# Four of thirty state products on VectorE, shorter statistics chains, new orders and banks in a small vision block

## The diff under test

DVE_WEIGHED names four units (0, 8, 13, 27) whose product by C VectorE makes in place of GpSimd, with semaphores of its own. Of the groups in PAIRED one, (1, 1), is taken out, so that TensorE sums all its states. The epsilon of each root is added on GpSimd, just ahead of the power, and no longer on VectorE; the mean of squares is taken by ScalarE's Square with the scale put in, and the step "second_mean" and the number DEQ2 go. The scales of both roundings are written anew (reciprocal of the maximum, then a product and a minimum), with the lower bound moved into a factor. The orders of all engines, the banks and the numbers of "warm" products are laid anew; the front has z ahead of the convolution. Two functions quantise_first and quantise_second are added on VectorE, and no order calls them.

```diff
+EPS_NORM, EPS_RMS, EPS_Q = 1e-5, 1e-6, 1e-5
+EPS_F = EPS_NORM * EPS_RMS / (1.0 + EPS_RMS)
+STEEP = 127.0 / EPS_Q
+STEEP_F = STEEP / math.sqrt(1.0 + EPS_RMS)
...
-PAIRED = {(0, 0), (0, 1), (0, 3), (1, 1), (2, 0)}
-PE_MADE = {(1, 0), (1, 1), (2, 0), (2, 1), (2, 2)}
+PAIRED = {(0, 1), (0, 3), (2, 0), (0, 0)}
+PE_MADE = {(2, 1), (2, 2), (1, 0), (1, 1), (2, 0)}
 TURNED = sorted({t for t, _ in PE_MADE})
+DVE_WEIGHED = {0, 8, 27, 13}
...
-    0: [("warm", 25, 0, 3), ("emb", 0, 0, 2), ("warm", 8, 0, 1), ("turnx", 0, 0, 3), ("xin", 0, 0, 7),
+    0: [("warm", 21, 0, 3), ("emb", 0, 0, 0), ("warm", 6, 0, 6), ("turnx", 0, 0, 0), ("xin", 0, 0, 1),
+        ("z", 0, 0, 4), ("conv", 0, 0, 5), ("conv", 0, 1, 5), ("conv", 0, 2, 5), ("conv", 0, 3, 7),
...
-        ("turn2", 0, 0, 3), ("up", 1, 0, 6), ("ffn2", 0, 0, 1), ("turn1", 2, 0, 3), ("gate", 2, 0, 3),
-        ("up", 2, 0, 0), ("warm", 11, 0, 7), ("turn2", 1, 0, 5), ("turn2", 2, 0, 4), ("ffn2", 1, 0, 3),
+        ("out", 2, 0, 0), ("turn1", 1, 0, 4), ("gate", 1, 0, 4), ("up", 1, 0, 6), ("warm", 15, 0, 7),
+        ("turn1", 2, 0, 2), ("turn2", 0, 0, 5), ("gate", 2, 0, 1), ("up", 2, 0, 4), ("warm", 14, 0, 7),
+        ("turn2", 1, 0, 4), ("ffn2", 0, 0, 1), ("warm", 3, 0, 7), ("turn2", 2, 0, 5), ("ffn2", 1, 0, 0),
...
+    1: [("make_delta", 0, 1), ("weigh_state", 0), ("weight_scales", 0), ("make_delta", 0, 2)],
...
+    9: [("weigh_state", 8), ("clamp_delta", 1, 0), ("split_bc", 1), ("make_delta", 1, 0)],
+    15: [("weigh_state", 13), ("scan_out", 0)],
...
-    28: [("scan_out", 1)],
-    len(UNITS): [("ffn_gate", 0), ("second_mean", 0), ("weigh", 0), ("out_moments", 1), ("ffn_amax", 0),
-        ("second_scales", 0), ("out_normal", 1), ("scan_out", 2), ("first_scales", 1), ("out_moments", 2),
-        ("out_normal", 2), ("first_scales", 2), ("ffn_gate", 1), ("second_mean", 1), ("ffn_amax", 1),
-        ("ffn_gate", 2), ("second_scales", 1), ("second_mean", 2), ("ffn_amax", 2), ("second_scales", 2),
-        ("final", 0), ("final", 1), ("final", 2)],
...
+    24: [("first_scales", 0)],
+    26: [("scan_out", 1)],
+    28: [("out_moments", 1)],
+    len(UNITS): [("ffn_gate", 0), ("weigh", 0), ("weigh_state", 27), ("ffn_amax", 0), ("second_scales", 0),
+        ("out_normal", 1), ("scan_out", 2), ("first_scales", 1), ("out_moments", 2), ("out_normal", 2),
+        ("first_scales", 2), ("ffn_gate", 1), ("ffn_amax", 1), ("ffn_gate", 2), ("second_scales", 1),
+        ("ffn_amax", 2), ("second_scales", 2), ("final", 0), ("final", 1), ("final", 2)],
...
+    10: [("conv_silu", 1, 0), ("weight_round", 0), ("z_silu", 0), ("z_silu", 1)],
...
-            def root(t, given, taken, var, to):
+            def root(t, given, taken, var, eps, to):
 
                 pool.wait_ge(S[given], t + 1)
+                own.then(pool.tensor_scalar(number(t, var), number(t, var), eps, None, ALU.add))
                 pool.tensor_tensor(number(t, to), number(t, var), mhalf[0:M[t]], ALU.pow).then_inc(S[taken], 1)
 
             def root_x(t):
-                root(t, "mv_ready", "rs_ready", VAR_E, RSTD)
+                root(t, "mv_ready", "rs_ready", VAR, EPS_NORM, RSTD)
 
             def root_a(t):
-                root(t, "mvA_ready", "rsA_ready", VAR_AE, RSTD_A)
+                root(t, "mvA_ready", "rsA_ready", VAR_A, EPS_NORM, RSTD_A)
 
             def root_f(t):
-                root(t, "mvF_ready", "rsF_ready", VAR_FE, RSTD_F)
+                root(t, "mvF_ready", "rsF_ready", VAR_F, EPS_F, RSTD_F)
 
             def root_2(t):
-                root(t, "ms2_ready", "rs2_ready", MSQ, RMS2)
+                root(t, "sumsq_ready", "rs2_ready", SUMSQ, EPS_RMS * FFN, RMS2)
...
-                if c == 0:
-                    freed(pool, "selC", t, i)
+                freed(pool, "selC", t, i)
                 h = ring[k % RING][:, 0:ns * M[t]]
                 pool.tensor_tensor(h, h, flat(Cs[t][:, s0:s0 + ns, :]), ALU.mult).then_inc(S["c_weighed"], 1)
-                pool.wait_ge(S["c_weighed"], k + 1)
+                pool.wait_ge(S["c_weighed"], weighed(k, False))
...
+            for name, *which in with_units(POOL_BEFORE, lambda k: [] if k in DVE_WEIGHED else [("weigh_state", k)]):
...
-                act.activation(flat(q2[t][0:M[t]]), y2[t][0:M[t]], ACT.Square, accum_out=number(t, SUMSQ)).then_inc(
+                act.activation(flat(q2[t][0:M[t]]), y2[t][0:M[t]], ACT.Square, scale=number(t, DEQ),
+                               accum_out=number(t, SUMSQ)).then_inc(
                     S["sumsq_ready"], 1)
...
-            def moments(t, src, mean, scale, eps, place):
+            def moments(t, src, mean, place, taken=None):
 
                 stats = st[t][0:M[t], 6 * place:6 * place + 6]
-                if place:
+                if taken:
+                    dve.bn_stats(stats, src).then_inc(S[taken], 1)
+                    dve.wait_ge(S[taken], t + 1)
+                else:
                     own.then(dve.bn_stats(stats, src))
-                else:
-                    dve.bn_stats(stats, src).then_inc(S["stats_taken"], 1)
-                    dve.wait_ge(S["stats_taken"], t + 1)
-                own.then(dve.bn_aggr(sm[t][0:M[t], mean:mean + 2], stats))
-                return dve.tensor_scalar(number(t, mean + 2), number(t, mean + 1), scale, eps, ALU.mult, ALU.add)
+                return dve.bn_aggr(sm[t][0:M[t], mean:mean + 2], stats)
...
+            def weigh_state(k):
+
+                t, i, c = UNITS[k]
+                s0, ns = SG[t][i]
+                dve.wait_ge(S["h_ready"], k + 1)
+                freed(dve, "selC", t, i)
+                h = ring[k % RING][:, 0:ns * M[t]]
+                dve.tensor_tensor(h, h, flat(Cs[t][:, s0:s0 + ns, :]), ALU.mult).then_inc(S["hc_weighed"], 1)
+                dve.wait_ge(S["hc_weighed"], weighed(k, True))
+                left = left_after_pairs(k)
+                if left < ns:
+                    a = h[:, 0:(ns - left) * M[t]]
+                    dve.tensor_tensor(a, a, h[:, left * M[t]:], ALU.add).then_inc(S["hC_ready"], 1)
+                else:
+                    dve.engine_nop().then_inc(S["hC_ready"], 1)
...
+            def scales(t, amax, fact, inv, quant, big, deq, n, done):
+
+                own.then(dve.reciprocal(number(t, inv), number(t, amax)))
+                dve.tensor_scalar(number(t, quant), number(t, inv), 127.0, number(t, fact), ALU.mult, ALU.min).then_inc(
+                    S[done], 1)
+                own.then(dve.tensor_scalar(number(t, big), number(t, amax), number(t, fact), 127.0, ALU.mult, ALU.max))
+                dve.tensor_scalar(number(t, deq), number(t, big), ws[0:M[t], n:n + 1], 1.0 / (127.0 * STEEP), ALU.mult,
+                                  ALU.mult).then_inc(S[done], 1)
+
             def first_scales(t):
                 dve.wait_ge(S["rsF_ready"], t + 1)
-                r, big = number(t, RSTD_F), number(t, BIG)
-                own.then(dve.tensor_scalar(big, number(t, AMAX), r, 1e-5, ALU.mult, ALU.max))
-                own.then(dve.reciprocal(number(t, INV), big))
-                dve.tensor_scalar(number(t, QUANT), number(t, INV), r, 127.0, ALU.mult, ALU.mult).then_inc(
-                    S["s1_ready"], 1)
-                d = number(t, DEQ)
-                dve.tensor_scalar(d, big, ws[0:M[t], 0:1], 1.0 / 127.0, ALU.mult, ALU.mult).then_inc(S["s1_ready"], 1)
-                dve.wait_ge(S["s1_ready"], 2 * t + 2)
-                dve.tensor_scalar(number(t, DEQ2), d, d, 1.0 / FFN, ALU.mult, ALU.mult).then_inc(S["deq2_ready"], 1)
+                own.then(dve.tensor_scalar(number(t, FACT), number(t, RSTD_F), STEEP_F, None, ALU.mult))
+                scales(t, AMAX, FACT, INV, QUANT, BIG, DEQ, 0, "s1_ready")
...
-            def second_mean(t):
-                dve.wait_ge(S["sumsq_ready"], t + 1)
-                dve.wait_ge(S["deq2_ready"], t + 1)
-                dve.tensor_scalar(number(t, MSQ), number(t, SUMSQ), number(t, DEQ2), 1e-6, ALU.mult, ALU.add).then_inc(
-                    S["ms2_ready"], 1)
-
             def second_scales(t):
                 dve.wait_ge(S["rs2_ready"], t + 1)
-                own.then(dve.tensor_scalar(number(t, FACT2), number(t, RMS2), number(t, DEQ), None, ALU.mult))
-                own.then(dve.tensor_scalar(number(t, BIG2), number(t, AMAX2), number(t, FACT2), 1e-5, ALU.mult,
-                                           ALU.max))
-                own.then(dve.reciprocal(number(t, INV2), number(t, BIG2)))
-                dve.tensor_scalar(number(t, QUANT2), number(t, INV2), number(t, FACT2), 127.0, ALU.mult,
-                                  ALU.mult).then_inc(S["s2_ready"], 1)
-                dve.tensor_scalar(number(t, LAST_DEQ), number(t, BIG2), ws[0:M[t], 1:2], 1.0 / 127.0, ALU.mult,
-                                  ALU.mult).then_inc(S["s2_ready"], 1)
+                own.then(dve.tensor_scalar(number(t, FACT2), number(t, RMS2), number(t, DEQ), math.sqrt(FFN) * STEEP,
```

(177 more changed lines are left out.)

## The computation

```python
h = patches(x) @ conv_w + conv_b + pos          # 16 tokens of 768 numbers, and one class token
n = layernorm(h)                                # hidden 192, 17 tokens an image
xi, z = split(n @ W_in)                         # 384 each
xc = silu(conv4(xi) + conv_b)
B, C = split(xc @ W_x)                          # 16 states
delta = softplus(xc @ W_dt + b_dt)
s = exp(delta * A) * s_before + delta * xc * B  # by token, channel and state
y = sum_over_states(s * C) + D * xc
h = h + layernorm((y * silu(z)) @ W_out) * gamma + beta
f = layernorm(h)
r = bitlinear(f, w_in, g_in)                    # rms norm, 8-bit rounding by the row's maximum, ternary weights
up, gate = split(r)
h = h + bitlinear(silu(gate) * up, w_out, g_out)
```

## The kernel as it stood

| what | value |
| --- | --- |
| time, median of three | 115.34 us |
| profiled execution, its own time | 115.5 us |
| its span in the trace (slowest core) | 113.7 us |
| PE busy | 101.5 us (89%) |
| DVE busy | 70.8 us (62%) |
| ACT busy | 68.8 us (60%) |
| POOL busy | 62.6 us (55%) |
| chain that ended last, by engine | PE 43%, ACT 31%, DVE 15%, issue 4%, POOL 3% |
| scans, DVE L750, x30 | 30.7 us, mean 1051 ns |
| products by C, POOL L469, x30 | 32.4 us, mean 1081 ns |
| roots, POOL L435, x12 | 7.2 us, mean 600 ns |

### Its profile

One profiled execution on the slowest core, in us unless ns is written; L12 is line 12 of the kernel. 1 busy time (PEld: TensorE's weight loads), 2 busy tenths in 40 slices (PEclk: granted clock), 3 DMA queues, 4 the chain that ended last, 5 costly groups with the idle time before them and its releaser, 6 DMA issues.

```text
span 113.7 us, 2041 instructions; the slowest of 8 cores (112.7 to 113.7 us)
## 1 busy us (share of the span) xinstructions
PE 101.5 (89%) x663; PEld 85.2 (75%) x663; DVE 70.8 (62%) x162; ACT 68.8 (60%) x177; POOL 62.6 (55%) x82
## 2 busy tenths in 40 slices
PE   6999979999999999999999699979999997728950
PEld 6998969998899999989874466864656876416930
...
GB/s 74 196 279 238 302 380 327 327 331 184 6 0 0 3 0 9 0 0 0 0 3 0 0 6 0 0 0 0 0 0 6 0 0 3 0 0 3 0 28 46
DMA packets 2480, 7.82 MB, mean 69 GB/s; under 512 B 402, under 2 KB 710, under 8 KB 2342
## 3 DMA queue, kind: packets, MB, share of 16 engines
...
## 4 chain that ended last, share of the span: by engine, by line
PE 43%; ACT 31%; DVE 15%; issue 4%; POOL 3%; DVEq 0%; ACTq 0%; POOLq 0%
ACT dec L593 21%; PE ps L853 8%; PE ps L914 7%; PE ps L869 6%; PE ps L889 4%; PE ps L926 4%; PE ps L1007 4%; PE ps L977 3%; DVE rings L750 3%; PE ps L1038 2%; ACT Cs L568 2%; POOL sm L435 2%; PE ps L865 1%; DVE st L665 1%; DVE sm L810 1%
## 5 line engine op out<-in xcount | busy, mean ns | idle before, releaser
L469 POOL TENSOR_TENSOR rings<-rings,Cs 128x408 f32<-128x408 f32 (+2 forms) x30 | 32.4, 1081 | 4.4 <-ACT Cs L568 3.1
L750 DVE TENSOR_TENSOR_SCAN rings<-dec,ps 128x408 f32<-128x408 f32 (+2 forms) x30 | 30.7, 1051 | 1.3 <-ACT dec L593 0.4
L593 ACT ACTIVATE dec<-dlt,A 128x96 f32<-128x96 f32 (+1 forms) x96 | 29.1, 401 | 0.0
L435 POOL TENSOR_TENSOR sm<-sm,mhalf 85x1 f32<-85x1 f32 (+1 forms) x12 | 7.2, 600 | 30.4 <-DVE sm L670 30.0
L977 PE MATMUL ps<-rings,ident 128*128 128x255 f32 (+3 forms) x84 | 19.2, 373 | 0.9 <-POOL rings L474 0.9
L914 PE MATMUL ps<-xinT,cw 128*128 128x96 f32 (+5 forms) x144 | 18.5, 288 | 0.1
L914 PEld LDWEIGHTS ps<-xinT,cw 128*128 128x128 f32 x144 | 18.0, 191 | 0.3 <-ACT xinT L542 0.3
L977 PEld LDWEIGHTS ps<-rings,ident 128*128 128x128 f32 x84 | 14.2, 189 | 3.7 <-POOL rings L474 1.0
L853 PE MATMUL ps<-ones 128*128 128x128 f32 x92 | 14.8, 334 | 1.1 <-POOL ones L419 1.1
L853 PEld LDWEIGHTS ps<-ones 128*128 128x128 f32 x92 | 14.6, 250 | 1.4 <-POOL ones L419 1.1
L1007 PE MATMUL ps<-cw 85*128 85x425 f32 (+1 forms) x30 | 13.0, 557 | 0.1
...
...
## 6 DMA issues: line engine op xcount, KB each, us to landing
...
```

The source lines that it names most:

```text
L435: pool.tensor_tensor(number(t, to), number(t, var), mhalf[0:M[t]], ALU.pow).then_inc(S[taken], 1)
L469: pool.tensor_tensor(h, h, flat(Cs[t][:, s0:s0 + ns, :]), ALU.mult).then_inc(S["c_weighed"], 1)
L593: last = act.activation(to, src, ACT.Exp, scale=A[:, c, s:s + 1])
L750: dve.tensor_tensor_scan(ring[k % RING][:, 0:n], flat(dec[g][:, c, TILES_OF[g].index(t), s0:s0 + ns, :]), w, 0.0, ALU.mult, ALU.add).then_ ...
```

## Timing with the edit

New time over old: 1.0348, so slower.

The changed kernel takes 119.25 us (median of five runs, 119.05 to 119.4) against 115.34 us: ratio 1.0348, 95% interval 1.0330 to 1.0366. Its profiled execution took 119.25 us too. Ratios and intervals leave out executions in which one die was over 1% longer than the other at a lower clock, or the time was over 1.5% above the kernel's fastest. The eight cores do the same work and yet differ by 5 us.

A forecast was written before the change was run, and what follows sets the result against it. The prediction saw no single bound: VectorE and GpSimd nearly full from about 58 to 88 us, then the third tile's latency chain. Gains 0.6 + 0.2 + 0.5 + 0.2 = 1.5 us, taken as 1.3, gave 114.0 us, range 112.9 to 115.2.

The forecast's parts named there:

- Fewer dummies and z ahead of the convolution bring 0.2 us in the front: Front: fewer dummy matmuls and z before the convolution should save about 0.2 us, limited by ScalarE's order.
- Fifteen dummies keep the clock up in the tail and save 0.5 us: Tail: fifteen dummy matmuls keep TensorE's clock up, so the last four FFN products run shorter, 0.5 us on the chain.
- VectorE's in-order queue, not GpSimd, sets the third tile's gated product, 0.6 us earlier.: End of the full middle stretch: VectorE's order of work, not GpSimd, would time the third tile's gated product, 0.6 us earlier.
- The tail's shorter chains bring 0.2 us, the epsilon steps are even.: Tail: second scales lose one step, 0.2 us; epsilon steps moved from VectorE to GpSimd come out about even, twice.
- The slower path that was named: VectorE's full stretch 1.2 us longer, three new GpSimd chain steps adding 0.6: about 116.2 us; chance of slower 0.15.

## Review

### Why the prediction was wrong

**The main cause.** The change laid the front and the tail so that TensorE stands idle a little longer in two places, and on most cores its granted clock then falls from 1.0 to 0.5; the time is that of the slowest of eight cores, so it pays both falls. The kernel after takes 119.25 us; with three more dummy products ahead of the first transposition 116.11 us; with five more around the last state sum besides 114.01 us, 1.2% faster than the kernel before (115.34 us). The two falls thus cost 5.24 us, and what is left of the change gained 1.3. A part of that is the clock again: the kernel before falls at 100 to 103 us, and the kernel with both places filled, in the profiled execution, not before 110. That filling the idle times keeps the clock up is shown (a mean of 0.992 or more on every core of four executions, where five cores of the kernel after have 0.942); how much idle time it takes, and why some cores hold, is not.

**"Fewer dummies and z ahead of the convolution bring 0.2 us in the front": the step that failed.** Where the clock holds the direction is right: on a core that never fell the convolution starts at 17.33 us, on one of the kernel before whose first dummies went to full pace at the same time (about 7.2 us) at 17.46, 0.13 us gained. But the cut from eight dummies to six, with a statistics chain 0.1 us longer, raised the idle time ahead of the first transposition from 0.23 to 0.81 us, with 0.52 us more right after it. The granted clock, at 1.0 until then, fell to 0.5 at 14.6 to 15.8 us on six of eight cores in the profiled execution. On a core that fell, z, input product and convolution took 14.38 us, on one that did not 11.09. I counted the dummies as work saved and did not ask what they keep up.

**"Fifteen dummies keep the clock up in the tail and save 0.5 us": the second failing step.** They stand behind the place where the clock falls: ahead of them TensorE idles 0.53 us before the last state sum and 0.98 us before the output product (before the change: none and 0.84 us). On a core that fell there, at 97.3 us, the thirty matmuls of the dummies took 4.89 us and not 3.51, and the third tile's transposition, its data ready at 103.77 us, started at 106.00. With six dummies in place of fifteen (nine dummies ahead of the first transposition in both) the time went from 116.11 to 114.84 us. The kernel before falls later, at 100.2 to 102.8 us, and its eleven dummies there stand ahead of the second tile's transposition, off the chain that ends last.

**"VectorE's in-order queue, not GpSimd, sets the third tile's gated product, 0.6 us earlier."** The direction held and the size was too small: on a core that never fell 1.28 us earlier (94.10 against 95.38), 0.13 of it from the front. The attribution was half wrong. VectorE's queue is the immediate holder, but in it VectorE stands 1.06 us waiting for GpSimd's root of the first tile. With all thirty products on GpSimd, and both idle places filled, that wait is 2.27 us, the gated product 0.88 us later and the time 115.0 us, not 114.01. Moving products to VectorE does pay, through that root.

**"The tail's shorter chains bring 0.2 us, the epsilon steps are even."** Mis-sized. From the start of the third tile's statistics to the root's end, at the full clock: 1.52 us for 1.39, and the second time 1.74 for 1.48, as GpSimd's small step takes 0.22 and 0.44 us there where VectorE's took 0.15. (All twelve such steps took 3.9 us, so GpSimd has 2.2 us less to do, though the moved products and sums took 6 off it.) The second scales end 0.06 us nearer to their maximum, not 0.2, since the root now ends behind it. The last four FFN products fell from 1.87 to 1.03 us; from their start to the gated product behind them that is 0.36 us, not 0.5, as VectorE is then still busy with another tile's maximum. From gated product to the end: 15.96 us before, 15.88 after with the clock full. Expected was 0.7 us less, found 0.08. That the kernel with both idle places filled takes the 114.0 us of the forecast is luck: up to the gated product it gained about twice what was expected, behind it next to nothing.

**The slower path that was named** (VectorE's longer stretch and GpSimd's steps, put at 116.2 us, though its terms of 1.2 and 0.6 us make 117.1) is not what happened: with both left in, and the clock full, the kernel takes 114.01 us.

The same instructions with the same idle times fall on one core and hold on the next, and other cores fall in the next execution: in the profiled one core 3 alone has a clock of 1.000, in another of the five runs cores 0, 1 and 6 have it.
